# Two VectorE operations of a mask pipeline in the other order

**Profile.** The page is one execution under the profiler, slowest core; times in us unless marked ns, Lnnn a source line. Parts: engine busy times, 40 slices in busy tenths (PEclk is TensorE's granted clock), DMA queues, the critical chain, the costliest instruction groups (busy, mean ns, idle before and its releaser), DMA issues. The chain is left out here.

```text
span 2656.0 us, 28046 instructions
## 1 busy us (share of the span) xinstructions
PE 2272.2 (86%) x8832; PEld 1353.1 (51%) x8848; DVE 1865.0 (70%) x2684; ACT 1569.1 (59%) x2000; POOL 77.5 (3%) x43
## 2 busy tenths in 40 slices
PE   7999975999999614898799879987999645999999
PEld 3444424888887302454345434543454213777777
DVE  3788844777776275776787778777777544888888
ACT  2444423888887174677577757775777412555555
POOL 0000003000000000000000000000000003000000
PEclk8999976999999657999999999999999965999999
DMA  2676613213210116303511351136112531211310
GB/s 97 222 246 244 237 73 55 45 32 57 37 32 32 67 65 218 111 16 118 167 36 36 108 177 36 36 96 189 36 37 80 173 122 29 71 32 37 58 32 32
DMA packets 82450, 240.63 MB, mean 91 GB/s; under 512 B 6761, under 2 KB 7657, under 8 KB 70441
## 3 DMA queue, kind: packets, MB, share of 16 engines
q1 hardware_dynamic: 82362, 239.52, 29.8%
HBM read 226.51 MB, written 12.99 MB: 90 GB/s over the span
## 5 line engine op out<-in xcount | busy, mean ns | idle before, releaser
L1245 ACT ACTIVATE rows_picked<-rows_u,rows_big_gap 128x1024 fp8e4<-128x1024 f32 x640 | 698.8, 1140 | 229.3 <-PE rows_sel_ps L1191 218.7
L1191 PE MATMUL rows_sel_ps<-rows_picked,attn_vz 128*102 128x512 fp8e4 x2048 | 545.8, 387 | 134.1 <-DVE rows_picked L1367 109.5
L1191 PEld LDWEIGHTS rows_sel_ps<-rows_picked,attn_vz 128*102 128x102 bf16 x2048 | 246.1, 127 | 387.9 <-DVE rows_picked L1367 207.9
L719 DVE TENSOR_TENSOR ffn_hid_low<-ffn_hid,ffn_hid_high 128x512 fp32r<-128x512 f32 (+1 forms) x480 | 332.8, 707 | 114.2 <-ACT ffn_hid_high L675 108.4
L1367 DVE TENSOR_TENSOR rows_picked<-rows_picked,rows_edges 128x512 int32<-128x512 int32 x512 | 348.0, 684 | 41.6 <-ACT rows_picked L1245 37.9
L1293 DVE TENSOR_SCALAR rows_picked<-rows_u,attn_gap 128x1024 fp8e4<-128x1024 f32 x384 | 285.7, 744 | 102.9 <-PE rows_sel_ps L1191 101.9
L1167 PE MATMUL rows_pair_ps<-rows_edges,attn_vz 128*102 128x512 fp8e4 x1024 | 304.5, 384 | 58.3 <-DVE rows_edges L1275 58.3
L675 ACT CAST ffn_hid_high<-ffn_hid 128x512 fp32r<-128x512 f32 (+1 forms) x480 | 288.8, 619 | 16.3 <-DVE ffn_hid L751 16.3
L686 ACT ACTIVATE ffn_hid<-ffn_up_ps,experts_bup 128x512 f32<-128x512 f32 x288 | 199.3, 696 | 68.8 <-PE ffn_up_ps L660 68.1
L270 PE MATMUL graph_feat_ps<-graph_sim,graph_g 128*128 128x512 f32 x512 | 232.8, 598 | 5.0 <-ACT graph_sim L300 5.0
L1167 PEld LDWEIGHTS rows_pair_ps<-rows_edges,attn_vz 128*102 128x102 bf16 x1024 | 131.5, 129 | 183.8 <-issue 105.8
(11 more groups left out here) (167 smaller groups left out, 3000.4 us busy)
## 6 DMA issues: line engine op xcount, KB each, us to landing
rows_adj<-adj SPq DMA_DIRECT2D x158, 512.0 KB, 4.5
graph_adj<-adj SPq DMA_DIRECT2D x64, 1024.0 KB, 4.8
ffn_gates<-gates SPq DMA_DIRECT2D x16, 2048.0 KB, 14.5
rows_u<-u_rows SPq DMA_DIRECT2D x17, 1024.0 KB, 4.7
s_rows<-nodes_factors SPq DMA_DIRECT2D x8, 512.0 KB, 2.6
rows_scale<-s_rows SPq DMA_DIRECT2D x8, 512.0 KB, 5.2
staged_up<-up SPq DMA_DIRECT2D x1, 2728.0 KB, 13.8
staged_up<-up SPq DMA_DIRECT2D x1, 2304.0 KB, 9.0
```

Of the source, the lines that this page charges most:

```text
L719: nc.vector.tensor_tensor(hid_part[1][at], hid[at], hid_part[0][at], ALU.subtract).then_inc(low_ready, 1)
L1191: last = nc.tensor.matmul(sel_ps[0:2 * PART, i, hf, :], vz[:, j, g, i * 2 * PART:(i + 1) * 2 * PART], mask(picked[:, j % RING, i, hf * (WO ...
L1245: last = nc.scalar.activation(mask(picked[:, j % RING, i, :]), u[:, g % 2, i, :], ACT.Relu, bias=big_gap[:, j, h:h + 1], scale=-BIG, satur ...
```

**Starting point.**

| | before |
|---|---|
| time, median of 3 | 2651.92 us (2651.89 to 2653.25) |
| the profiled execution's own time | 2657.81 us |
| its span | 2656.0 us |
| TensorE (PE) busy | 2272.2 us, 86% |
| VectorE (DVE) busy | 1865.0 us, 70% |
| ScalarE (ACT) busy | 1569.1 us, 59% |
| the AND, L1367, x512 | 348.0 us busy, 684 ns each |
| the comparison, L1293, x384 | 285.7 us busy, 744 ns each |
| ScalarE's mask, L1245, x640 | 698.8 us busy, 1140 ns each |
| idle of PE ahead of the matmuls on `rows_picked`, L1191 | 134.1 us |

**Reference program.**

```python
def _L1_gnn_ref(x, W, b, a, adj_matrix):
    ...
    attn_logits = logit_parent[:, None, :] + logit_child[None, :, :]
    attn_logits = jax.nn.leaky_relu(attn_logits, 0.2)
    attn_logits = jnp.where(jnp.abs(adj_matrix)[..., None] != 0.0, attn_logits, 0.0)
    attn_probs = jax.nn.softmax(attn_logits, axis=1)
    out = jnp.einsum('ijh,jhc->ihc', attn_probs, node_feats)
    return out.reshape(num_nodes, -1)
```

**Modification.** For each step j VectorE issues the comparison for step j + 1 and then the AND of step j. Now it issues the AND of step j first and the comparison for step j + 1 after it. All waits go with their instruction. New edges, when a step has them, still come ahead of both, and holes, sums and the finishing parts behind both.

```diff
@@ -1358,8 +1358,6 @@
                                     make_edges(c, TILES - 3 + j, n * TILES + (j - 2 + RING))
                                 if g == 3 and j >= 3:
                                     make_edges(c + 1, j - 3, n * TILES + (j - 2 + RING))
-                                if j + 1 < TILES:
-                                    compare(n, g, j + 1)
                                 if g == 0:
                                     dve.wait_ge(edges_ready, c * TILES + (j + 3))
                                 dve.wait_ge(raw_ready, n * TILES + (j + 1))
@@ -1368,6 +1366,8 @@
                                     picked[:, j % RING, :, :], picked[:, j % RING, :, :],
                                     edges[:, j:j + 1, :].broadcast_to([P, 2, WORDS]),
                                     ALU.bitwise_and).then_inc(picked_ready, 1)
+                                if j + 1 < TILES:
+                                    compare(n, g, j + 1)
                                 if j in HOLE_UNITS:
                                     make_holes(c, g, HOLE_UNITS[j])
                                 if j == 28:
```

**Outcome.** Run time went up by 0.74%.

| | before | after |
|---|---|---|
| median | 2652.59 us (2651.89 to 2654.45, 4 runs) | 2671.57 us (2670.07 to 2676.63, 4 runs) |
| the profiled execution's own time | 2657.81 us | 2670.07 us |
| its span | 2656.0 us | 2668.3 us |

The ratio is 1.0074, with a 95% interval of 1.0056 to 1.0091: the change makes the kernel slower by about 19 us, outside the range of the prediction (2644 to 2661 us). The profiled execution of the kernel before took 5.2 us more than the median of its runs, that of the changed kernel 1.5 us less than its own, so the two traces differ by 12.3 us only.

The account below looks back on a forecast made before the run. TensorE was taken to set the pace mostly inside groups, and transfers where new edges load. Borders at +6 to +9 us, less 3, less 4.5, gave about +1 us, hence 2653 us, range 2644 to 2661.

Parts of the forecast that it names:

- the border: Between two groups: the comparison hidden in VectorE's wait for ScalarE falls behind it; 8 to 12 borders pay, 6 to 9 us.
- the finishing stretches: Six epilogue stretches where VectorE falls behind: an AND not behind a comparison comes 0.75 us earlier, about 4.5 us off.
- inside a group: In a group's 32 steps: TensorE mostly sets the pace where the change acts; only the order changes, nothing removed or added.
- the stretches that load edges: Transfers hold the cadence; the AND ends 0.75 us earlier, once at the end of each of four, about 3 us off.

**Why the prediction was wrong.**

**The main cause.** At a border between two groups VectorE waits for ScalarE before its first two ANDs. The old order ran a comparison inside each wait; the new order runs them behind. At nine of the 15 borders it takes 2.74 us from the first AND to the sums in place of 1.88 (0.86 us more), and TensorE, which can't begin the new group until the sums are taken, idles 1.83 us in place of 0.92, which is 8.2 us in all. The same happens once in each of three groups where VectorE begins to finish the chunk before, 2.9 us in all. With the old order put back at the two border steps and in the stretch where VectorE finishes the chunk before, and the new order kept everywhere else, the kernel took 2655.74 us against 2656.79 us (ratio 0.9996, 0.9987 to 1.0005). With the new order at the two border steps alone it took 2669.21 us against 2656.79 us (1.0042). The prediction foresaw the border. It failed where it set a gain of 4.5 us in the finishing stretches against it, and where it priced TensorE's idle at its own length.

**Right: inside a group the order is worth nothing.** The prediction said that TensorE sets the pace there. In the five groups without new edges or finishing work the time from step 2 to step 31 is equal to 0.01 us in both traces, although VectorE's waits changed places (101.9 us of waiting for TensorE became 90.1 us more of waiting for ScalarE).

**Right in mechanism and total, too small for each: the borders.** The prediction had 8 to 12 borders that pay 0.7 us each, 6 to 9 us in all. It is nine at 0.91 us, 8.2 us, inside that. It counted the comparison and left out that the second AND would stand right behind the comparison that it needs. An instruction that waits for nothing starts 0.66 us after a comparison, the dependent AND 0.85 us after. The Trainium skill, VectorE: DVE Perf Modes, section The DRAIN you can't avoid, reports that a semaphore after each of eight copies in a row added nothing to their time; here an AND that waits for the comparison right ahead of it starts 0.19 us later than an instruction that waits for nothing, and for this kernel the measurement decides. With a second comparison put between the two, and the first still behind the wait, 0.2 us came back at each border, and the kernel as a whole was no faster than with the change (2672.42 us against 2654.08 us before).

**Wrong: the finishing stretches.** The prediction took 4.5 us off, since an AND would no longer stand behind a comparison. In a queue that is never idle the reordering doesn't shorten anything: between two ANDs there is still one comparison and one piece of finishing work. What counts is how the queue enters the stretch. Before, it had the comparison for step 22 done inside a wait; after, that comparison stood behind the wait and ahead of the finishing work (starting at 1352.60 us, behind the AND of step 21 at 1351.99). Each of the three groups in which this starts takes 0.95 us longer by it, 2.9 us in all: a gain of 4.5 us was forecast and a loss of 2.9 us came. The other three stretches, at the start of the second groups, changed by 0.05 us.

**Open: the stretches that load edges.** The prediction took 3 us off, 0.75 us at the end of each of four. The cadence is the transfers', as predicted (VectorE waits 119.6 us for them in the whole run, 119.0 before). Whether the 3 us came can't be told. The five groups that make edges, with the borders behind three of them, take 396.1 us in the trace before and 3.2 us less after the change, the size that was forecast. But in the other kernels with the new order at most steps of these groups they take 3.1 us less and 2.0, 2.5 and 2.9 us more than before, and in the two with the old order there 0.1 us less and 4.6 us more. That scatter, 7.8 us between the ends, is larger than the term.

**Left out: the clock.** Where TensorE idles longer at a border, it can be granted half its clock behind it. At one border the idle grew from 0.81 to 1.73 us, the granted clock of the next microseconds was 0.62 in place of 1.00, and the same work took 1.68 us longer. Of 32 borders with over 1.5 us of idle, in four traces, 10 were followed by such a stretch; of 32 with less, 2. The Trainium skill, TensorE: Matmul & The Clock Gate, section HAM oscillation — how this bites in real kernels, describes a kernel in which TensorE falls back to half rate in every one of its (longer) waits for DMA and pays for the return each time. These traces agree in part: 0.57 to 0.62 was granted in the stretches looked at, but only some of the borders have one. The prediction priced idle time of TensorE at its own length alone.

**The sum.** The prediction's terms, 6 to 9 us less 7.5 us, give -1.5 to +1.5 us, with the middle at 0 where it wrote +1; that decides nothing. The profiled executions differ by 12.3 us (2670.07 - 2657.81), and the starts of the matmuls on the masks divide them: 8.2 us at the nine borders, 4.8 us from three more half-clock stretches behind them, 2.9 us by finishing, 3.2 us less in the groups that make edges, 0.4 us less in all else. The medians differ by 19.0 us, with an interval of about 15 to 24 us. The other 6.7 us lie in executions without a trace, and which term they belong to is open; with the order put back at the borders and in the finishing stretch they are gone as well. The share of the clock was not isolated by a run: filling TensorE's idle at the borders with other work, which would show it, was not tried.

**What to carry to other kernels.**

When two operations of an in-order engine are swapped, look for the waits that one of them fills now, and price the swap where a deadline follows right behind such a wait (here the sums that free PSUM), not in the steady state. A filler that has nothing to wait for belongs ahead of the instruction that waits, and a consumer is better not placed right behind its producer on the same engine. Idle time of TensorE can cost more than its length, when the clock falls behind it.

**What the runs showed of the hardware that was not expected.**

- Two neighbours on VectorE without a dependence start 0.66 us apart though the first is recorded as 0.74 or 0.75 us long; with the second waiting on the first it is 0.85 us.
- The clock of TensorE may or may not fall behind the same idle: with 1.53 to 1.64 us at the borders one kernel had no half-clock stretch at eight of them, another, with the same idle, four. At 1.68 us for one such stretch, a few more or fewer of them are of the size by which runs of one kernel differ (2670.07 to 2676.63 us for the changed kernel).
- Groups that wait for transfers differ from trace to trace by up to 7.8 us in sum over eight kernels, with no order by what was changed. A single trace of each kernel can't show a term of 3 us there.
